# Rows of B and C copied to all partitions straight from SBUF, one row per load

## The chip, the cores and the metric

The kernel runs on all 8 cores of one Trainium2 chip. Each core takes two of the sixteen sequences and computes both layers for them; the cores exchange nothing. The metric is the device time of the slowest core in microseconds, as a median over several executions. Beside it stands one profiled execution, of which every duration below is read. The engines of a core are PE (matmul; PEld is its weight load), DVE (vector), ACT (activation functions), POOL (GpSimd) and SP, which computes nothing here and issues all DMA transfers from one instruction stream; SPq in a row is that stream. A core has 16 DMA engines.

## The reference, cut to what matters

Input is `x` of 16 sequences, each 256 steps of 256 channels, in float32. Layer 0 is a selective scan and a feed-forward block with ternary weights; layer 1 is a sliding-window attention (16 heads, window 64) and a second feed-forward block. Each of the four blocks ends in `x = layernorm(x + block(x))`. The change touches the selective scan alone:

```
x_dbl = einsum('bld,ed->ble', x, x_proj_w)          # 128 + 16 + 16 outputs
B = x_dbl[..., 128:144];  C = x_dbl[..., 144:160]   # 16 states each
delta = softplus(einsum(x_dbl[..., :128], dt_proj_w) + dt_proj_b)
h_t[d, n] = exp(delta[t, d] * A[d, n]) * h_{t-1}[d, n] + delta[t, d] * u[t, d] * B[t, n]
y[t, d]   = sum_n h_t[d, n] * C[t, n]  +  u[t, d] * D[d]
```

Channels `d` lie on partitions (two halves of 128) and time `t` along the free dimension. B and C depend on the state `n` and the time but not on the channel, so the row `B[:, n]` of 256 values (1 KB) is needed as an operand on all 128 partitions, and so is `C[:, n]`.

## The kernel before

The program is written by hand, engine by engine. `ORDER_TEXT` (lines 45 to 139) gives each engine the order of its pieces; a piece is named `sequence.stage.kind.number`. The stages are P (projections), S (scan), A (first feed-forward), B (attention) and C (second feed-forward). Each engine walks through its list in order and waits on semaphores inside a piece, so a late piece holds up everything behind it on its engine.

The 16 states of a sequence are handled in 8 pairs. For pair `n` of sequence `j`:

- `dbu` (line 471) multiplies `delta*u` by the two rows of B and writes a slot of `hs_slots` (4 slots). Ten pairs run on DVE, which reads B from PSUM, where PE spread the rows (`spread`, line 1079). Six run on POOL, which reads B from one of two SBUF slots `bs`. Those six are loaded by SP.
- `dA` (line 734) on ACT makes the decay factors in three PSUM banks.
- `state` (line 867) on DVE is the scan itself, one instruction per state.
- `prod` (line 488) multiplies both states by the two rows of C, from one of four SBUF slots `cs` (two of them are halves of `gate2`, so rows of the profile call them `gate`). Fourteen of the sixteen run on POOL, two on DVE. It waits for `c_in`, the semaphore of the C load.
- `sum` (line 1053) on PE transposes the result into the accumulating PSUM bank of `y` and frees the slot of `hs_slots` (semaphore `ys`).

The rows of B and C come from the projection `bcproj`. ACT copies them into SBUF (line 712): `bc_rows[j]` is `o_ch[0:32, j]`, with row `n` of B on partition `n` and row `n` of C on partition `16 + n`. On SP the piece `rows` waits for this copy and stores the 32 rows (32 KB) to a DRAM tensor `scratch` (line 624). Each piece `B` or `C` waits for that store (line 628) and for the slot to be free, and then one DMA reads a pair of rows from DRAM for each partition and writes it there (line 643): 256 KB written in all. There are 22 such loads, 6 of B and 16 of C. The last one is `1.S.C.7`.

SP's list also holds the weights: `raw.0` to `raw.2` (up, gate and down of the first feed-forward, 1 MB each), and `weight.0` to `weight.4` (qkv 768 KB, out 256 KB, and gate, up, down of the second feed-forward, 1 MB each). All go into the same hardware queue in the order of SP's list. PE's piece `0.B.k` waits for `weight.1` to `weight.4` (line 1030). PE's list has `1.S.sum.6 1.S.sum.7 0.B.turn.1 0.B.k` in this order: all of the attention, and all that follows, stands behind the last sum of the scan of sequence 1.

Of the kernel before, what the change touches and what calls it, by code (L numbers as in the profile page):

```python
# [4 lines left out]
F32 = mybir.dt.float32  # L5
# [6 lines left out]
P = 128  # L12
D = 256
DH = D // P
T = 256
TT = T // P

NS = 16
# [112 lines left out]
        0.C.norm.3.0 0.C.norm.3.1 1.C.norm.3.0 1.C.norm.3.1  # L131
    """,
    "sp": """
        0.P.rows 0.S.raw.0 0.S.B.2 0.S.C.0 0.S.C.1 0.S.C.2 0.S.weight.0 0.S.C.3 0.S.B.5 0.S.C.4 1.P.rows
        0.S.raw.1 0.S.C.5 1.S.B.1 1.S.B.3 0.S.C.6 0.S.C.7 0.S.raw.2 1.S.C.0 1.S.C.1 0.S.weight.1 1.S.C.2
        0.S.weight.2 1.S.B.5 1.S.C.3 1.S.C.4 1.S.C.5 0.S.weight.3 1.S.C.6 1.S.B.7 1.S.C.7 0.S.weight.4
        0.C.store.0 0.C.store.1 1.C.store.0 1.C.store.1
    """,
# [16 lines left out]
SLOTS_B, SLOTS_C = 2, 4  # L155
# [19 lines left out]
def build(nc, xT, params, xprojT, dtT, wupT, wgateT, wdownT, wqkvT, woutT, wgT2, wuT2, wdT2, out):  # L175
    SEQS = xT.shape[1] // T

    scratch = nc.dram_tensor("bc_rows", [SEQS, 2 * NS, T], F32, kind="Internal").ap()
    with ExitStack() as ctx:
        def sb(name, shape, dt=F32):  # L180
            return ctx.enter_context(nc.sbuf_tensor(name, shape, dt))
# [84 lines left out]
        bc_rows = [o_ch[0:2 * NS, j] for j in range(SEQS)]  # L266
# [27 lines left out]
        def sem(name):  # L294
            return ctx.enter_context(nc.semaphore(name))

        def sig(name, per):
            return Signal(sem(name), per)
# [21 lines left out]
        drm, bcm = sig("dr_made", 1), sig("bc_made", 1)  # L320
        drc, bch = sig("dr_copied", 1), sig("bc_copied", 1)
        btm, btc = sig("b_turned", 1), sig("b_turned_copied", 1)
        s_rows = [sem(f"bc_stored_{j}") for j in range(SEQS)]
        dtp = sig("dt_made", 1)
        sp = sig("softplus_steps", 2)
        lg = sig("softplus_logs", 1)
# [4 lines left out]
        b_in, c_in = ([sem(f"{name}_loaded_{n}") for n in range(slots)] for name, slots in  # L331
                      (("B", SLOTS_B), ("C", SLOTS_C)))
# [102 lines left out]
        def pieces(which, eng, piece, prepare=None):  # L435

            for j, stage, kind, *at in ORDERS[which]:
                if prepare and j == 0:
                    prepare((stage, kind, *at))
                if not shared(which, eng, j, stage, kind, *at):  # L440
                    piece(j, kind, *at)
# [5 lines left out]
        def shared(which, eng, j, stage, kind, *at):  # L447
# [23 lines left out]
            elif kind == "dbu":  # L471

                n, g = at[0], j * NP + at[0]
# [5 lines left out]
                if which == "dve":  # L479
                    eng.wait_ge(s_spread, B_SPREAD.index((j, n)) + 1)  # L480
                    rows = b_ps
                else:
                    k = B_LOADED.index((j, n))
                    eng.wait_ge(b_in[k % SLOTS_B], 16 * (k // SLOTS_B + 1))
                    rows = bs[k % SLOTS_B][:]
                eng.tensor_tensor(hs_slots[g % STATES], du[j][:].unsqueeze(1).broadcast_to([P, 2, DH, T]),  # L486
                                  rows.unsqueeze(2).broadcast_to([P, 2, DH, T]), ALU.mult).then_inc(dbu.sem, 1)
            elif kind == "prod":

                n, g = at[0], j * NP + at[0]  # L490
                scn.wait(eng, j, 2 * n + 2)
                eng.wait_ge(c_in[g % SLOTS_C], 16 * (g // SLOTS_C + 1))
                if j or n:
                    ch.wait(eng, j, n)
                eng.tensor_tensor(hs_slots[g % STATES], hs_slots[g % STATES],  # L495
# [2 lines left out]
            elif kind == "sizes":  # L498

                n = at[0]  # L500
# [39 lines left out]
            elif kind == "high2":  # L540

                n = at[0]
# [8 lines left out]
            elif kind == "low2":  # L551

                n = at[0]
# [40 lines left out]
        @block.sync  # L594
        def _(sp_):
            def load(dst, src, lot):
                sp_.dma_start(dst, src).then_inc(s_load[lot], 16)

            def rows_of(j):
                sp_.dma_start(x_ch[j][:], xT[:, j * T:(j + 1) * T].rearrange("(k p) t -> p k t", p=P)  # L600
                              ).then_inc(x_in[j], 16)

            rows_of(0)
            load(w_xp[:], xprojT.rearrange("(k p) e -> p k e", p=P), 0)
            load(w_dt[:], dtT, 1)
            load(par[:], params, 2)
            rows_of(1)
            weights = ((qkv_raw, wqkvT), (w_out, woutT), (w2_raw[0], wgT2), (w2_raw[1], wuT2), (w2_raw[2], wdT2))

            def piece(j, kind, *at):  # L610
                if kind == "raw":

                    n = at[0]
                    w, rows = ((wupT, DH), (wgateT, DH), (wdownT, EK))[n]
                    sp_.dma_start(w_raw[:, n, :].rearrange("p (k e) -> p k e", k=rows),
                                  w.rearrange("(k p) e -> p k e", p=P)).then_inc(s_raw[n], 16)
                elif kind == "weight":
                    n = at[0]
                    dst, w = weights[n]
                    load(dst[:], w.rearrange("(k p) e -> p k e", p=P), 4 if n == 0 else 3)  # L620
                elif kind == "rows":

                    bch.wait(sp_, j, 1)
                    sp_.dma_start(scratch[j], bc_rows[j]).then_inc(s_rows[j], 16)
                elif kind in ("B", "C"):

                    n = at[0]
                    sp_.wait_ge(s_rows[j], 16)
                    if kind == "C":
                        k = j * NP + n  # L630
                        slot, loaded, row = cs[k % SLOTS_C], c_in[k % SLOTS_C], NS
                        if k >= SLOTS_C:
                            ch.wait(sp_, (k - SLOTS_C) // NP, (k - SLOTS_C) % NP + 1)
                    else:
                        k = B_LOADED.index((j, n))
                        slot, loaded, row = bs[k % SLOTS_B], b_in[k % SLOTS_B], 0
                        if k >= SLOTS_B:
                            before, unit = B_LOADED[k - SLOTS_B]
                            dbu.wait(sp_, before, unit + 1)
                        if k == 1:  # L640
                            drm.wait(sp_, SEQS - 1, 1)
                            bcm.wait(sp_, SEQS - 1, 1)
                    sp_.dma_start(slot[:], scratch[j, row + 2 * n:row + 2 * n + 2].partition_broadcast(P)
                                  ).then_inc(loaded, 16)
                elif kind == "store":
                    t = at[0]
                    xn[3 + t].wait(sp_, j, 1)
                    sp_.dma_start(out[j * T + t * P:j * T + (t + 1) * P, :], x_tok[j][:, t]).then_inc(odma.sem, 16)

            pieces("sp", sp_, piece)  # L650
            odma.wait(sp_, SEQS - 1, 16 * TT)

# [607 lines left out]
```

## Time and profile before

| What | Value |
|---|---|
| Median of 3 runs | 186.66 us (186.16 to 187.27) |
| The profiled execution | 185.9 us |
| Its span, slowest core (core 6) | 184.2 us |
| Spans of the other cores | 180.4 to 183.7 us |
| Busy: PE, DVE, ACT, POOL | 151.6, 146.1, 125.0, 96.5 us |
| DMA on SP's queue | 8656 packets, 14.54 MB, 29.9% of 16 engines' span |
| HBM read and written | 13.94 MB and 0.59 MB |
| Chain that ended last | PE 55%, DVE 10%, POOL 10%, DMA 9% |

The span runs from the first to the last instruction of a core; the profiled time is 1.7 us longer than the span of the slowest core. "Busy" is the sum of an engine's instruction time. The chain that ended last is followed back from the last instruction, at each step to what released it. The scan fills the part up to about 84 us; the rest is attention and second feed-forward.

### The profile page before, as it was taken

The numbers are of one execution on the slowest core, as the hardware profiler recorded it, in microseconds if no ns is written. First come the engines' busy times: TensorE is split into PE (matmuls) and PEld (weight loads), VectorE is DVE, ScalarE is ACT, GpSimd is POOL, SyncE is SP. The second block draws the span as 40 slices with busy tenths as digits, with TensorE's granted clock in tenths as the row PEclk, the third lists the DMA queues.
The fourth block names the chain that finished last, engine by engine and source line by source line (L and its number), as shares of the span: only waits on it lengthen the run. The fifth ranks groups of instructions, "written<-read, shape, count | busy, mean of one in ns | idle before, by whom it ended". The sixth has DMA issues, their size and how long they took to land.

```text
span 184.2 us, 3315 instructions; the slowest of 8 cores (180.4 to 184.2 us)
## 1 busy us (share of the span) xinstructions
PE 151.6 (82%) x1122; PEld 132.4 (72%) x1122; DVE 146.1 (79%) x276; ACT 125.0 (68%) x323; POOL 96.5 (52%) x73
## 2 busy tenths in 40 slices
PE   7666382956969669675999999999999999999990
PEld 2335272935959568564997887877869989999990
DVE  0159998899797999987899889897896727478973
ACT  2179689998977469805889989989996642553100
POOL 7302999999899956992088401218910092200031
PEclk9999758585586969999999999999999999999997
DMA  5478989889637566000000000000000000000011
GB/s 126 92 240 198 280 169 214 170 195 334 221 132 196 206 76 209 0 0 0 4 0 2 2 4 0 4 0 0 0 5 0 4 2 0 4 0 0 4 52 62
DMA packets 8672, 14.74 MB, mean 80 GB/s; under 512 B 784, under 2 KB 4560, under 8 KB 8656
## 3 DMA queue, kind: packets, MB, share of 16 engines
q1 hardware_dynamic: 8656, 14.54, 29.9%
q8 instruction: 9, 0.15, 0.3%
q14 instruction: 7, 0.06, 0.1%
HBM read 13.94 MB, written 0.59 MB: 79 GB/s over the span
## 4 chain that ended last, share of the span: by engine, by line
PE 55%; DVE 10%; POOL 10%; DMA 9%; issue 8%; ACT 6%; POOLq 0%; SPq 0%; DVEq 0%; ACTq 0%
PE ps L1036 26%; PE ps L1138 8%; DMA w_raw<-wdownT 7%; PE ps L1185 6%; POOL hs L495 5%; PE ps L1210 3%; PE ps L1172 3%; PE ps L1174 3%; PE ps L1173 3%; DVE hs L873 2%; DMA w_xp<-xprojT 2%; PE ps L1066 2%; ACT ps L742 2%; DVE th L924 1%; POOL rstd L688 1%
## 5 line engine op out<-in xcount | busy, mean ns | idle before, releaser
L742 ACT ACTIVATE ps<-delta,A_neg 128x255 f32<-128x255 f32 x64 | 27.0, 461 | 6.4 <-DVE hs L873 5.8
L873 DVE TENSOR_TENSOR_SCAN hs<-ps,hs 128x512 f32<-128x512 f32 x24 | 28.4, 1208 | 0.7 <-ACT ps L742 0.5
L813 ACT ACTIVATE P<-ps,nb 128x128 f32<-128x128 f32 (+1 forms) x64 | 24.4, 411 | 1.2 <-DVE nb L976 1.0
L1066 PE MATMUL ps<-ident,hs 128*128 128x128 f32 x96 | 18.5, 357 | 6.7 <-POOL hs L495 6.5
L688 POOL TENSOR_TENSOR rstd<-var_eps,half_neg 128x2 f32<-128x2 f32 (+1 forms) x10 | 6.3, 634 | 32.9 <-DVE var_eps L896 32.7
L1066 PEld LDWEIGHTS ps<-ident,hs 128*128 128x128 f32 x96 | 15.6, 188 | 8.5 <-POOL hs L495 8.0
L538 POOL TENSOR_TENSOR Kx<-k_parts,head 128x1024 fp32r<-128x1024 f32 x6 | 11.4, 1896 | 18.4 <-DVE k_parts L948 13.8
L924 DVE SCALAR_TENSOR_TENSOR th<-th,ps 128x256 f32<-128x256 f32 x32 | 12.8, 413 | 8.6 <-ACT gate L771 7.6
L495 POOL TENSOR_TENSOR hs<-hs,cs 128x1024 f32<-128x1024 f32 x7 | 16.5, 2361 | 2.7 <-DVE hs L873 2.4
L976 DVE TENSOR_REDUCE nb<-ps 128x2 f32<-128x384 f32 (+1 forms) x24 | 13.9, 595 | 2.3 <-PE ps L1174 2.3
L486 POOL TENSOR_TENSOR hs<-du,bs 128x1024 f32<-128x1024 f32 x4 | 9.5, 2367 | 10.7 <-DVE hs L486 10.7
L813 ACT ACTIVATION_READ_ACCUMULATOR P<-ps,nb 128x1 f32 x64 | 14.3, 224 | 0.0
L1138 PE MATMUL ps<-w_down,h_lo 128*128 128x256 f32 x48 | 12.9, 293 | 1.5 <-DVE hid L931 1.4
L769 ACT ACTIVATE th<-ps 128x256 f32<-128x256 f32 x16 | 6.1, 382 | 11.6 <-PE ps L1036 10.5
L1185 PE MATMUL ps<-ident,P 128*128 128x128 f32 x96 | 13.2, 275 | 0.5 <-ACT PT L823 0.3
L1036 PE MATMUL ps<-x_lo,w_up 128*128 128x256 f32 x32 | 10.2, 335 | 3.5 <-DVE hid L931 3.4
L1138 PE MATMUL ps<-w_down,h_hi 128*128 128x256 f32 x48 | 12.3, 281 | 0.0
L1185 PEld LDWEIGHTS ps<-ident,P 128*128 128x128 f32 x96 | 10.9, 141 | 1.7 <-issue 1.3
L1172 PE MATMUL ps<-Kx,q_lo 128*128 128x384 f32 (+1 forms) x24 | 10.8, 450 | 0.0
L1090 PE MATMUL ps<-ident,b_tok 128*128 128x128 f32 x40 | 8.0, 336 | 3.2 <-DVE hs L486 1.9
L1138 PEld LDWEIGHTS ps<-w_down,h_lo 128*128 128x128 f32 x48 | 9.1, 189 | 1.9 <-issue 1.6
L495 POOL TENSOR_TENSOR hs<-hs,gate 128x1024 f32<-128x1024 f32 x4 | 10.0, 2490 | 0.7 <-POOL hs L495 0.3
(176 smaller groups left out, 534.0 us busy)
## 6 DMA issues: line engine op xcount, KB each, us to landing
cs<-bc_rows SPq DMA_DIRECT2D x8, 256.0 KB, 6.7
gate<-bc_rows SPq DMA_DIRECT2D x8, 256.0 KB, 6.8
bs<-bc_rows SPq DMA_DIRECT2D x6, 256.0 KB, 7.3
w_raw<-wupT SPq DMA_DIRECT2D x1, 1024.0 KB, 5.6
w_raw<-wgateT SPq DMA_DIRECT2D x1, 1024.0 KB, 7.8
w_raw<-wdownT SPq DMA_DIRECT2D x1, 1024.0 KB, 12.3
w_gate<-wgT SPq DMA_DIRECT2D x1, 1024.0 KB, 8.3
w_up<-wuT SPq DMA_DIRECT2D x1, 1024.0 KB, 7.0
```

The costliest lines, as they stand in the source:

```text
L495: eng.tensor_tensor(hs_slots[g % STATES], hs_slots[g % STATES], cs[g % SLOTS_C][:].unsqueeze(2).broadcast_to([P, 2, DH, T]), ALU.mult).the ...
L538: eng.tensor_tensor(Kx[:, u % 2], k_parts[:, u].bitcast(F32).unsqueeze(1).broadcast_to([P, HU, T]), head[:].unsqueeze(2).broadcast_to([P, ...
L742: last = act.activation(dA[g % len(dA)][:, h, 1:], delta[j][:, h, 1:], ACT.Exp, scale=A_neg[:, h, i:i + 1])
L813: last = act.activation(dst, bank(j, "B", kind, u, b)[:, n * wid:(n + 1) * wid], ACT.Exp, bias=nb[:, u % 2, q, h:h + 1], accum_out=den[:, ...
L873: dve.tensor_tensor_scan(flat, dA[(j * NS + i) % len(dA)].rearrange("p h t -> p (h t)"), flat, 0.0, ALU.mult, ALU.add).then_inc(scn.sem, 1)
L924: dve.scalar_tensor_tensor(m, m, 1.0, pb[:, 0:T], ALU.add, ALU.mult).then_inc(mmd[f].sem, 1)
L976: dve.tensor_reduce(nb[:, u % 2, q, h0:h0 + n], bank(j, "B", kind, u, b)[:, :n * wid].rearrange("p (n w) -> p n w", n=n), AX.X, ALU.max, n ...
L1036: last = nc.tensor.matmul(dst, l, r, start=n == 0, stop=n == len(pairs) - 1)
L1066: last = nc.tensor.matmul(y[:, t * D + h * P:t * D + (h + 1) * P], hs_slots[(j * NP + n) % STATES][:, m, h, t * P:(t + 1) * P], ident[:], ...
L1138: last = nc.tensor.matmul(pb[:, 0:D], l, r, start=q == 0 and n == 0, stop=q == EK // 2 - 1 and n == len(terms) - 1)
L1172: nc.tensor.matmul(dst, q_lo[:, u, q0:q0 + P], k_, start=True, stop=False)
L1185: last = nc.tensor.transpose(pb[:, n * P:(n + 1) * P], x, ident[:])
```

## The change

The store to DRAM, its semaphore and the piece `rows` go. Each piece `B` or `C` now waits for ACT's copy of the rows itself, and issues two DMAs in place of one: each reads one row, from one partition of SBUF, 128 times, and writes it to the 128 partitions of the slot. Both add 16 to the same semaphore, and the readers wait for 32 per use. In SP's list `raw.0` now stands first. The order of all other pieces is unchanged.

```
     "sp": """
-        0.P.rows 0.S.raw.0 0.S.B.2 0.S.C.0 ... 0.S.B.5 0.S.C.4 1.P.rows
-        0.S.raw.1 ...
+        0.S.raw.0 0.S.B.2 0.S.C.0 ... 0.S.B.5 0.S.C.4         0.S.raw.1 ...
...
-    scratch = nc.dram_tensor("bc_rows", [SEQS, 2 * NS, T], F32, kind="Internal").ap()
...
-        s_rows = [sem(f"bc_stored_{j}") for j in range(SEQS)]
...
-                    eng.wait_ge(b_in[k % SLOTS_B], 16 * (k // SLOTS_B + 1))
+                    eng.wait_ge(b_in[k % SLOTS_B], 32 * (k // SLOTS_B + 1))
...
-                eng.wait_ge(c_in[g % SLOTS_C], 16 * (g // SLOTS_C + 1))
+                eng.wait_ge(c_in[g % SLOTS_C], 32 * (g // SLOTS_C + 1))
...
-                elif kind == "rows":
-
-                    bch.wait(sp_, j, 1)
-                    sp_.dma_start(scratch[j], bc_rows[j]).then_inc(s_rows[j], 16)
                 elif kind in ("B", "C"):
 
                     n = at[0]
-                    sp_.wait_ge(s_rows[j], 16)
+                    bch.wait(sp_, j, 1)
...
-                    sp_.dma_start(slot[:], scratch[j, row + 2 * n:row + 2 * n + 2].partition_broadcast(P)
-                                  ).then_inc(loaded, 16)
+                    for m in range(2):
+                        sp_.dma_start(slot[:, m], bc_rows[j][row + 2 * n + m:row + 2 * n + m + 1]
+                                      .unsqueeze(1).broadcast_to([1, P, T])
+                                      ).then_inc(loaded, 16)
```

## Rows read from the trace of the kernel before

**Rows 1.** Chain of waits in order of time: start us, us, what.
```profile
19.47 2.33 POOL hs L495
...
31.92 12.31 DMA w_raw<-wdownT
...
52.46 2.33 POOL hs L495
...
84.24 0.67 PE ps L1105 x4
```

**Rows 2.** Busy time of each engine by stretch, granted clock, DMA share, GB/s.
```profile
8.00:20.00 12.00, 6.85 (x39) 4.71 (x38) 8.85 (x10) 9.97 (x27) 2.89 (x2) 1.00 0.82 217
20.00:40.00 20.00, 13.41 (x66) 11.94 (x66) 18.71 (x20) 18.09 (x30) 19.25 (x10) 0.66 0.89 191
75.00:84.00 9.00, 6.29 (x48) 5.63 (x48) 7.95 (x18) 2.49 (x6) 7.95 (x5) 1.00 0.00 0
84.00:184.20 100.20, 93.17 (x796) 83.39 (x796) 76.87 (x177) 64.81 (x213) 31.02 (x23) 0.99 0.02 7
```

**Rows 3.** Timeline of POOL, first and last products: start, duration, idle time before.
```profile
17.11 2.36 POOL L486 TENSOR_TENSOR hs<-du,bs 128x1024 f32<-128x1024 f32 x1 [10.70 <-DVE hs L486]
...
80.25 2.35 POOL L495 TENSOR_TENSOR th<-th,gate 128x1024 f32<-128x1024 f32 x1 [0.17 <-POOL hs L495]
```

**Rows 4.** Timeline of PE where the scan ends.
```profile
82.66 1.09 PE L1066 MATMUL ps<-ident,th 128*128 128x128 f32 x8 [1.25 <-POOL th L495]
84.24 0.66 PE L1105 MATMUL ps<-ident,x_tok 128*128 128x128 f32 x4 [0.49 <-DVE x_tok L902]
86.51 0.36 PE L1036 MATMUL ps<-x_hi,w_qkv_lo 128*128 128x256 f32 x1 [1.61 <-DVE x_lo L910]
```

**Rows 5.** DMA issues of SP: start us, us of issuing.
```profile
6.65 0.34 SPq L624 DMA_DIRECT2D bc_rows<-o_ch  x1
7.02 0.43 SPq L615 DMA_DIRECT2D w_raw<-wupT  x1
8.13 0.34 SPq L643 DMA_DIRECT2D bs<-bc_rows  x1
...
64.28 0.32 SPq L643 DMA_DIRECT2D gate<-bc_rows  x1
64.65 0.43 SPq L597 DMA_DIRECT2D w_down<-wdT  x1
```

**Rows 6.** DMA issues by tile: count, KB each, median us from issue to landing.
```profile
cs<-bc_rows SPq DMA_DIRECT2D x8, 256.0 KB, 6.7
...
w_raw<-wupT SPq DMA_DIRECT2D x1, 1024.0 KB, 5.6
...
out<-x_tok SPq DMA_DIRECT2D x4, 128.0 KB, 1.7
```

**Rows 7.** DMA packets in 7.47:7.75, the first row store (32 partitions to DRAM).
```profile
DMA packets 47, 0.03 MB, mean 117 GB/s; under 512 B 15, under 2 KB 47, under 8 KB 47
## 3 DMA queue, kind: packets, MB, share of 16 engines
q1 hardware_dynamic: 47, 0.03, 49.8%
```

**Rows 8.** The same in 177.12:177.56, a store of the output (128 partitions to DRAM).
```profile
DMA packets 136, 0.13 MB, mean 293 GB/s; under 512 B 10, under 2 KB 136, under 8 KB 136
...
q1 hardware_dynamic: 136, 0.13, 82.2%
```

**Rows 9.** The same in 59.2:60 (packets of 4 KB) and in 14:16 (B and C).
```profile
DMA packets 80, 0.32 MB, mean 404 GB/s; under 512 B 1, under 2 KB 1, under 8 KB 80
...
DMA packets 287, 0.52 MB, mean 260 GB/s; under 512 B 33, under 2 KB 33, under 8 KB 287
```

**Rows 10.** Who SP waited for: us in total, times, longest.
```profile
SPq L172 <- POOL hs L495: 26.1, 8, 7.8
...
SPq L643 <- DMA bc_rows<-o_ch: 3.6, 2, 2.9
```

More of the change, by code:

```diff
@@ L133 @@
     "sp": """
-        0.P.rows 0.S.raw.0 0.S.B.2 0.S.C.0 0.S.C.1 0.S.C.2 0.S.weight.0 0.S.C.3 0.S.B.5 0.S.C.4 1.P.rows
-        0.S.raw.1 0.S.C.5 1.S.B.1 1.S.B.3 0.S.C.6 0.S.C.7 0.S.raw.2 1.S.C.0 1.S.C.1 0.S.weight.1 1.S.C.2
+        0.S.raw.0 0.S.B.2 0.S.C.0 0.S.C.1 0.S.C.2 0.S.weight.0 0.S.C.3 0.S.B.5 0.S.C.4         0.S.raw.1 0.S.C.5 1.S.B.1 1.S.B.3 0.S.C.6 0.S.C.7 0.S.raw.2 1.S.C.0 1.S.C.1 0.S.weight.1 1.S.C.2
         0.S.weight.2 1.S.B.5 1.S.C.3 1.S.C.4 1.S.C.5 0.S.weight.3 1.S.C.6 1.S.B.7 1.S.C.7 0.S.weight.4
```

## The prediction

> **What bounds the kernel now.** I read the stretches first, then the chain of waits, then the DMA. From 84 us on PE is busy 93.17 of 100.20 us at a clock of 0.99 [rows 2]: that part is PE's, and no B or C row is used in it. Up to 84 us it is the scan: in 20 to 40 us POOL is busy 19.25, DVE 18.71 and ACT 18.09 of 20 us, so three engines share the bound. The chain confirms it: it runs through POOL's products (2.33 us each at 19.47 and at 52.46), once through a weight load (12.31 us), and leaves the scan at 84.24 us with the turn of the attention [rows 1]. No load of B or C lies on it. SP waited 3.6 us in all for the store of the rows, but 26.1 us for slots that POOL's products had to free [rows 10]: it issues loads early, and the slots hold it back, not DRAM. The loads take 6.7 us to land [rows 6], behind four slots of C, and are hidden.
>
> So the wait that the change removes costs nothing today. Whether the new loads stay hidden decides all.
>
> **What is removed.** Two stores of 32 KB and their waits. The first load of B is issued at 8.13 us in place of some 6.65 us [rows 5], but POOL's first use is at 17.11 us and waited for DVE, not for the load [rows 3]. Gain on the path: 0. HBM is read 22 x 256 KB = 5.8 MB less of 13.9 MB, which could help the weight load on the chain; that is weighed in a rival.
>
> **What is moved.** `raw.0` no longer stands behind the wait for ACT's copy; SP issues it some 3.5 us earlier, at about 3.3 us, behind the inputs that were issued ahead of it. It lands at 7.02 + 5.6 = 12.6 us now [rows 5, 6]. The x and projection loads are ahead in the queue, so the first matmul is not delayed. Gain or loss: 0, and the first B packets can start at about 11 us, when those of `raw.0` are through.
>
> **What is added.** 22 more issues of 0.32 to 0.34 us on SP [rows 5], about 7 us spread over the scan on a stream that idles over 26 us; hidden. The wait for ACT's copy of the rows replaces the wait for the store and is always earlier. The packets: a pair was 128 packets of 2 KB and becomes 256 of 1 KB. If the 16 engines could work on them at their own pace, that is 16 per engine at 46 ns, 0.74 us, about as before.
>
> **Where I expect the cost.** All 128 packets of a load read the same 1 KB of one partition. The trace before has no such load, but it has two stores that differ in how many partitions they read. A store of output reads 128 partitions; its packets of 1 KB fill 82.2% of 16 engines over 0.44 us, 5.79 us for 126 packets, 46 ns each [rows 8]. The store of the rows reads 32 partitions; its packets, as large and on the same way to DRAM, fill 49.8% of 16 engines over 0.28 us, 2.23 us for 32 packets, 70 ns each, or 65 ns with some 10 ns granted to each of the 15 tiny ones [rows 7]. With a quarter of the partitions a packet takes 1.4 to 1.5 times as long although fewer run at once. I read this as a limit on the source side: several engines read through one place, and it gives each a part. With a single source partition all 16 engines meet in one place, and the transfer is serial.
>
> Its pace: an engine alone moves 404 / 16 = 25.3 GB/s in 4 KB packets, 40.6 ns per KB [rows 9]. The lower end is 65 / 2 = 33 ns, as if pairs of engines had shared one place all through the store of the rows; the upper end is a whole packet of 46 ns [rows 8]. I take 40.6 ns, the pace of one stream without a packet's start. A pair of rows is 256 packets: 10.4 us (8.4 to 11.8). Today 22 pairs flow within the scan; in 14 to 16 us they move at 260 GB/s [rows 9], 1 us a pair. Were there no such limit at all, a pair costs that 1 us and the case is the rival below.
>
> The Trainium skill ("SBUF — State Buffer", section "Door 1: The DMA port swizzle") says the same of writes and of bandwidth in general: four neighbouring partitions, with the four 32 further on, share one of 16 ports, and a transfer within partitions 0..3 reached 27.6 GB/s. The store of the rows agrees in kind: 32 partitions would be 8 ports for 16 engines. By its 27 GB/s a packet is 38 ns and a pair 9.7 us; the total would be some 15 us below mine, by an estimate.
>
> **The sum.** The queue is first in, first out, and all loads and weights go through it. The slots no longer hold it back: with a load every 10 us and a product every 2.36 us, a slot is long free, and three or four loads always stand issued. So the load of C for the last pair lands after:
> - 11 us, start of the first B packets;
> - 22 x 10.4 = 228.7 us of B and C;
> - the weights among them (`weight.0`, `raw.1`, `raw.2`, `weight.1`, `weight.2`, `weight.3`: 5.24 MB), serial on the engines with them: 13 us at 404 GB/s [rows 9], 24 us at the 217 GB/s of 8 to 20 us [rows 2]; I take 16, since HBM now has little else to do;
> - about 1.5 us to land (a whole store of 128 KB takes 1.7 us [rows 6]).
>
> That is 257.2 us. Then come the last product on POOL, 2.35 us [rows 3], and the last sum on PE, 1.09 us, with 0.1 between [rows 3, 4]: 260.7 us. Then the attention's turn follows, at 84.24 us before [rows 4], with 184.2 - 84.24 = 100.0 us behind it: 360.7 us. Sequence 0's first feed-forward, which competed for PE and DVE in the scan, is done in the shadow of the loads. The last weight, issued right behind the last C load as before [rows 5], is needed by `0.B.k`, 2.3 us after the turn [rows 4]; at 404 GB/s its 1 MB takes 2.6 us from 256 us on, so it is just hidden; without that cover it costs 1 to 3 us. PE has little work for 250 us; in 20 to 40 us, at 13.41 us busy of 20, the granted clock was 0.66, in the stretch from 84 us on 0.99 [rows 2]. I expect the tail to begin at 1.2 GHz and add 3 us (0 to 6). Span 363.7 us; with the 1.7 us around the span 365.4, and with the profiled execution (185.9) 0.8 us below the median (186.66), 366 us.
>
> The ends: 33 ns, 13 us of weights and no clock loss give 366 - 43 - 3 - 3 = 317; 46 ns, 24 us and 6 us give 366 + 30 + 8 + 3 = 407.
>
> **The rivals.**
> - *Serial, but in one engine.* The DMA may not be spread over the engines, since its source has one partition. Then a row is 128 x 46 ns = 5.9 us on one engine, 44 rows 259 us: the upper end of the same range, told apart by the DMA share of the scan, near 1/16 instead of full. I hold this for a small part of the serial case, as the destination has 128 partitions.
> - *Partly parallel.* Engines drift apart in the queue, some at one row and some at the next with another source place, or the place serves two at a time. At half the price the B and C term falls by 114 us: 252 us. For it: the store of the rows lost only 1.4 to 1.5 times. Against it: neighbouring pairs lie in neighbouring partitions, and all engines start each load together. Chance 0.11, 200 to 317 us.
> - *Not slower: reads of one row go at the engines' pace.* Then a pair costs 0.74 us and HBM has 5.8 of 13.9 MB less to read. What is on the chain is the load of `w_raw<-wdownT`, 12.31 us [rows 1], against 5.6 for `raw.0` [rows 6]. Half of the difference is 3 us, and the chain then falls back to POOL's products: 186.7 - 3 = 183.7 us; 186.7 if those bound it anyway. This holds from the point at which the packets of one row overlap four wide or more (a pair in 2.6 us, about POOL's pace for a product). Against it stand the 65 ns of rows 7, which only a limit of DRAM writes could explain otherwise. Chance 0.09 faster, 0.04 unchanged. The Trainium skill ("DMA: Bandwidth & Descriptors", section "Where 436 GB/s comes from") speaks for this side: between SBUF and SBUF the fabric's 435 GB/s bind rather than the lower limit of HBM; by it a pair would take 0.6 us, an estimate.
> - *A little slower.* Reads overlap, but a doubled number of packets and issues delays a few products: 44 issues and 0.74 against 0.65 us a pair (256 KB at 404 GB/s [rows 9]), 1 to 4 us: 189 us. Chance 0.03.
>
> **How the numbers follow.** Serial 0.73, at 366 us, its own range 317 to 407; partly parallel 0.11; a little slower 0.03; unchanged 0.04; faster 0.09. Slower by over 0.5% (what a measurement of this kernel can tell from no change) is 0.87. The range for 8 in 10 takes in the serial case and most of the partly parallel one: 230 to 410 us.
>
> **What would show it.** In the profile after, loads of B and C with a first landing near 12 us, later 30 to 45 us because three or four stand in the queue; SP waiting no more for slots at once but POOL and DVE idle for them by 7 to 8 us per pair; DMA share near full from 11 to 256 us at about 25 to 30 GB/s; packets of 1 KB that take 10 times 46 ns or more; the attention's turn at about 260 us and 100 to 106 us behind it. Wrong it is if packets of B and C take 46 ns with 16 in flight and the turn stays near 84 us, or if a share near 1/16 shows one engine at work.

## The result and the profile after

The changed kernel takes 298.18 us (median of 4 runs, 297.64 to 298.86) against 186.41 us for the kernel before (4 runs, 185.89 to 187.27): 1.594 times as long, 95% interval 1.585 to 1.604. Its profiled execution took 297.64 us, with a span of 295.9 us on core 0. The forecast of a large loss came true, and the time lies within the stated range, but below the forecast of 366 us and even below the lower end of that forecast's own case, 317 us. Every time compared here is of undisturbed executions; of the kernel `e7_first_only` only one of four was undisturbed, and its time below is that one, while its trace is of another.

The page of the changed kernel (busy us with the share of the span; tenths in 40 slices; queue, packets, MB and share of 16 engines; DMA issues with median us to landing):

```profile
PE 162.1 (55%) x1122; PEld 140.4 (47%) x1122; DVE 146.2 (49%) x276; ACT 125.3 (42%) x323; POOL 94.0 (32%) x73
...
PEclk9995555557555557558559555599999999999999
DMA  6888788698778898888788886500000000000001
...
q1 hardware_dynamic: 11728, 14.47, 52.4%
...
HBM read 8.18 MB, written 0.52 MB: 29 GB/s over the span
...
L492 POOL TENSOR_TENSOR hs<-hs,cs 128x1024 f32<-128x1024 f32 x7 | 16.4, 2349 | 40.0 <-DMA cs<-o_ch 32.3
...
cs<-o_ch SPq DMA_DIRECT2D x16, 128.0 KB, 14.7
```

No engine does more work than before: DVE is busy 146.2 us against 146.1, POOL 94.0 against 96.5. PE's 162.1 us against 151.6 are the same 1122 matmuls at a lower granted clock (0.75 on the mean against 0.91). The engines wait. The products on POOL, line 492 now, stood idle 40.0 us before seven of them, 32.3 of these for a load of C; before, no load of B or C appeared in POOL's waits. The bytes on the queue are the same (14.47 MB against 14.54) and HBM is read 5.8 MB less, yet the queue's share of its 16 engines rose from 29.9% of 184 us to 52.4% of 296 us: 55 against 155 us of full work. So a packet now takes longer, 0.21 us on the mean against 0.10.

The same kernel in 93 to 99 us, a stretch with rows only; beside it the stretch from 20 to 180 us by engine:

```profile
DMA packets 183, 0.16 MB, mean 27 GB/s; under 512 B 27, under 2 KB 183, under 8 KB 183
```

```profile
20.00:180.00 160.00, 47.46 (x230) 42.19 (x230) 52.07 (x71) 48.93 (x83) 47.25 (x23) 0.57 0.82 65
```

With 16 engines some 83% busy the core moves 27 GB/s in 93 to 99 us, where the B and C loads of the kernel before moved 260 [rows 9]. Divided out, 1 KB leaves the source every 38 ns. From 20 to 180 us it is 65 GB/s, as weights and some faster moments are in it.

Where the scan ends (timelines of POOL, DVE and PE; start, us):

```profile
181.43 2.34 POOL L483 TENSOR_TENSOR th<-du,bs 128x1024 f32<-128x1024 f32 x1 [19.66 <-DMA bs<-o_ch]
...
190.17 2.37 POOL L492 TENSOR_TENSOR th<-th,gate 128x1024 f32<-128x1024 f32 x1 [2.88 <-DVE th L868]
```

```profile
187.76 2.33 DVE L868 TENSOR_TENSOR_SCAN th<-ps,th 128x512 f32<-128x512 f32 x2
```

```profile
192.12 0.41 PE L1133 MATMUL ps<-w_down,h_hi 128*128 128x256 f32 x1
...
195.94 0.66 PE L1100 MATMUL ps<-ident,x_tok 128*128 128x128 f32 x4 [1.08 <-DVE x_tok L897]
```

The turn of the attention starts at 195.94 us instead of 84.24 [rows 4], 111.7 us later. Behind it lie 295.9 - 195.94 = 100.0 us, as before. The whole loss is in the scan.

### The profile page after: what moved, and what is told of

Its sections match the earlier page's. It is cut to its first block, busy times and chain, and to the rows that moved or that the text cites. A ratio compares the mean times of both kernels' runs of the same rounds, so it can differ in the third digit from the quotient of the medians.

```text
span 295.9 us, 3335 instructions; the slowest of 8 cores (291.6 to 295.9 us)
## 1 busy us (share of the span) xinstructions
PE 162.1 (55%) x1122; PEld 140.4 (47%) x1122; DVE 146.2 (49%) x276; ACT 125.3 (42%) x323; POOL 94.0 (32%) x73
## 3 DMA queue, kind: packets, MB, share of 16 engines
q1 hardware_dynamic: 11728, 14.47, 52.4%
## 4 chain that ended last, share of the span: by engine, by line
SPq 53%; PE 33%; DMA 5%; issue 3%; DVE 3%; POOL 1%; ACT 1%; POOLq 0%; DVEq 0%
SPq L637 46%; PE ps L1031 15%; PE ps L1133 6%; SPq L594 5%; DMA bs<-o_ch 5%; PE ps L1180 4%; PE ps L1205 2%; SPq L612 2%; PE ps L1167 2%; PE ps L1169 2%; PE ps L1168 2%; PE ps L1008 1%; DVE h_lo L524 1%; PE ps L1100 1%; POOL rstd L683 1%
## 5 line engine op out<-in xcount | busy, mean ns | idle before, releaser
L1061 PE MATMUL ps<-ident,hs 128*128 128x128 f32 x96 | 22.2, 409 | 63.6 <-POOL hs L492 59.1
L1061 PEld LDWEIGHTS ps<-ident,hs 128*128 128x128 f32 x96 | 18.1, 214 | 66.9 <-POOL hs L492 62.2
L492 POOL TENSOR_TENSOR hs<-hs,cs 128x1024 f32<-128x1024 f32 x7 | 16.4, 2349 | 40.0 <-DMA cs<-o_ch 32.3
L1133 PE MATMUL ps<-w_down,h_lo 128*128 128x256 f32 x48 | 15.9, 343 | 16.5 <-POOL h_lo L524 14.3
L492 POOL TENSOR_TENSOR hs<-hs,gate 128x1024 f32<-128x1024 f32 x4 | 9.4, 2356 | 32.0 <-DMA gate<-o_ch 32.0
L1133 PEld LDWEIGHTS ps<-w_down,h_lo 128*128 128x128 f32 x48 | 11.2, 233 | 17.5 <-POOL h_lo L524 14.6
L751 ACT ACTIVATE x_hi<-ps 128x512 fp32r<-128x512 f32 x6 | 3.6, 598 | 33.1 <-PE ps L1100 32.9
L1133 PE MATMUL ps<-w_down,h_hi 128*128 128x256 f32 x48 | 15.0, 326 | 0.0
L501 ACT ACTIVATE w_down<-w_raw 128x2048 fp32r<-128x2048 f32 x1 | 1.9, 1909 | 30.6 <-DMA w_raw<-wdownT 30.6
L1031 PEld LDWEIGHTS ps<-x_lo,w_up 128*128 128x128 f32 x32 | 7.0, 219 | 16.5 <-DVE hid L926 16.5
L483 DVE TENSOR_TENSOR hs<-du,ps 128x1024 f32<-128x1024 f32 x8 | 9.6, 1205 | 8.0 <-PE ps L1085 8.0
## 6 DMA issues: line engine op xcount, KB each, us to landing
cs<-o_ch SPq DMA_DIRECT2D x16, 128.0 KB, 14.7
```

What stands on the lines that cost most here:

```text
L1031: last = nc.tensor.matmul(dst, l, r, start=n == 0, stop=n == len(pairs) - 1)
L1061: last = nc.tensor.matmul(y[:, t * D + h * P:t * D + (h + 1) * P], hs_slots[(j * NP + n) % STATES][:, m, h, t * P:(t + 1) * P], ident[:], ...
L1133: last = nc.tensor.matmul(pb[:, 0:D], l, r, start=q == 0 and n == 0, stop=q == EK // 2 - 1 and n == len(terms) - 1)
```

## The experiments

The theory (S): all 16 engines read one partition in one load, and the source serves them one after the other. The rivals: the doubled number of DMAs and packets (N); copies from SBUF to SBUF as such (W); one limit for all sources together (P). Times are medians where more than one execution counts; where a ratio has an interval, it is of the kernel's runs to those of the kernel before on the same chip.

**One row per load, but from DRAM.** The kernel before with this edit, and waits for 32:

```
-                    sp_.dma_start(slot[:], scratch[j, row + 2 * n:row + 2 * n + 2].partition_broadcast(P)
-                                  ).then_inc(loaded, 16)
+                    for m in range(2):
+                        sp_.dma_start(slot[:, m:m + 1], scratch[j, row + 2 * n + m:row + 2 * n + m + 1]
+                                      .partition_broadcast(P)).then_inc(loaded, 16)
```

> The kernel before with its store to DRAM, but each pair of rows loaded by two DMAs of one row, so 44 loads with packets of 1 KB, as in the changed kernel. Theory S (all 16 engines read one partition of SBUF and are served one after the other): the source is DRAM, so 187 us (185 to 190). Rival N (the doubled number of DMAs, issues and packets makes the loss): near 298 us, at least 230.

Measured: 185.85 us (a second execution 187.56), where the kernel before took 185.79 to 188.18 us on the same chip. Its issues by tile:

```profile
cs<-bc_rows SPq DMA_DIRECT2D x16, 128.0 KB, 6.8
```

The issues and the smaller packets cost nothing that shows; a row lands in 6.8 us where a pair took 6.7 [rows 6]. N falls.

**From SBUF, but from 128 partitions.** The changed kernel with the input as source (the rows of B and C are left out of the computation where they are loaded):

```
-                        sp_.dma_start(slot[:, m], bc_rows[j][row + 2 * n + m:row + 2 * n + m + 1]
-                                      .unsqueeze(1).broadcast_to([1, P, T])
-                                      ).then_inc(loaded, 16)
+                        sp_.dma_start(slot[:, m], x_ch[j][:, m]).then_inc(loaded, 16)
```

> The changed kernel, with every one-row load replaced by one of the same size from SBUF to SBUF whose source is 128 partitions (the input x, so B and C are left out of the computation where rows are loaded). Same 44 DMAs, same packets, no DRAM. Theory S: 187 us (184 to 190). Rival W (copies from SBUF to SBUF are slow whatever they read): near 298 us. Rival N: near 298 us.

Measured: 187.56 us, ratio 1.003 (0.988 to 1.019). Of its stretch from 12 to 70 us:

```profile
gate<-x_ch SPq DMA_DIRECT2D x14, 128.0 KB, 2.6
cs<-x_ch SPq DMA_DIRECT2D x12, 128.0 KB, 2.9
...
w_raw<-wdownT SPq DMA_DIRECT2D x1, 1024.0 KB, 6.4
```

Same number of DMAs, same packets, same route: the loss of 111 us is gone with the narrow source. W falls. The run answers a second question. Rows land in under 3 us and `raw.2` in 6.4 where it took 12.3 on the chain [rows 1], and still the kernel is not faster, as far as the interval tells (it leaves room for 1.2%, some 2 us). The loads of B and C had been hidden. The weight load stood on the chain of the kernel before, but in this run the chain holds no load at all. So a source without this limit would have brought little or no gain.

**Successive rows in other groups of partitions.** The changed kernel with the columns of the projection permuted, and PE's transposes of the rows and the columns it spreads adapted to it:

```
+def place(s):
+    return s % 8 * 4 + s // 8
...
-                        sp_.dma_start(slot[:, m], bc_rows[j][row + 2 * n + m:row + 2 * n + m + 1]
+                        sp_.dma_start(slot[:, m], bc_rows[j][place(row + 2 * n + m):place(row + 2 * n + m) + 1]
```

> The changed kernel with the 32 rows of B and C permuted over the partitions 0 to 31 (the columns of the projection are permuted): row s lies on partition s%8*4 + s//8, so successive rows are four partitions apart instead of one. Theory S with a limit per group of partitions: engines that run ahead in the queue read the next row from another group, so rows overlap; 235 us (200 to 270). Rival P (the limit is one for all partitions, or overlap comes only with the weights from DRAM): 298 us (294 to 302). With a limit per single partition: 298 us too, since successive rows have other partitions in both.

Measured: 240.17 us, ratio 1.292 (1.286 to 1.297). Its stretch from 20 to 120 us:

```profile
20.00:120.00 100.00, 40.98 (x230) 36.74 (x230) 52.50 (x71) 49.24 (x84) 47.53 (x22) 0.66 0.80 102
```

At the same DMA share (0.80 against 0.82) the queue moves 102 GB/s instead of 65. The same computation with the same 44 loads is 58 us faster by the numbers of the partitions alone. A limit for all partitions together would not do that, so P falls. Nor would a limit per single partition, since successive rows lie in different partitions in both kernels. It is one for a group.

**All rows in one group.** The changed kernel, every load from partitions 0 to 3 (wrong rows of B and C are used):

```
-                        sp_.dma_start(slot[:, m], bc_rows[j][row + 2 * n + m:row + 2 * n + m + 1]
+                        sp_.dma_start(slot[:, m], bc_rows[j][(2 * n + m) % 4:(2 * n + m) % 4 + 1]
```

> The changed kernel, with all 44 loads reading rows 0 to 3 in place of their own (the row number modulo 4; wrong rows of B and C are used where rows are loaded). All sources now lie in one group of four partitions. Theory G (what the changed kernel gained over a strictly serial queue came from two groups being read at once): 44 x 5.0 = 220 us of rows, the weights partly beside them, last landing at about 235 us, 347 us (335 to 360). Rival V (the gain came from the weights from DRAM that move beside the rows): 298 us (294 to 305).

Measured: 338.1 us, ratio 1.806 (1.788 to 1.823). Its stretch from 20 to 220 us, and its turn of the attention:

```profile
20.00:220.00 200.00, 46.16 (x230) 41.06 (x230) 50.59 (x70) 48.37 (x81) 47.81 (x23) 0.56 0.84 53
```

```profile
234.18 0.66 PE L1100 MATMUL ps<-ident,x_tok 128*128 128x128 f32 x4 [1.66 <-DVE x_tok L897]
```

Here the rows are serial, as the forecast had them, and the gap to the changed kernel is 39.9 us. The last row of C is issued at 211.21 us and lands 16.7 us later, at 227.9 us; in the changed kernel it is issued at 175.52 us and lands 11.5 us later, at 187.0 us. From 11 us on, where the forecast lets the rows start, that is 216.9 us for 44 rows, 4.93 us a row, about the pace of rows alone. It leaves nothing for the weights. The packets of 46 to 50 us show why:

```profile
DMA packets 369, 0.84 MB, mean 211 GB/s; under 512 B 29, under 2 KB 127, under 8 KB 369
```

Between 512 B and 2 KB lie 98 packets of rows, 25 GB/s, and beside them move 242 larger packets of weights. So the rows keep their pace although much of the engines' time goes to weights. V falls for the 40 us: those came from rows of different groups read at the same time.

**The transfers by themselves.** The kernel before with transfers behind its last store, each (in (e) each series) waited for:

```
+            put(dr[:], 0, [1, P, T])                                     # (a) one partition to 128
...
+            sp_.dma_start(rd_ch[:], src).then_inc(s_probe, 16)           # (b) 128 partitions to 128
...
+            sp_.dma_start(th[:, 0:1], xT[0:1, 0:T].partition_broadcast(P)).then_inc(s_probe, 16)   # (c) DRAM
...
+            for k in (1, 2, 4, 8, 16):                                   # (d) 8 KB of one partition to k
...
+            for parts in ((0, 1, 2, 3, 32, 33, 34, 35), (0, 4, 8, 12, 16, 20, 24, 28), (0, 4, 0, 4, 0, 4, 0, 4)):
+                for e, part in enumerate(parts):                         # (e) eight rows each
+                    put(h2[:, e], part, [1, P, T])
+                wait()
```

> The kernel before, with transfers measured by themselves behind its last store, each waited for before the next: (a) one row of 1 KB from one partition to 128 partitions; (b) 1 KB from each of 128 partitions to 128 partitions; (c) one row of 1 KB from DRAM to 128 partitions; (d) 8 KB of one partition to 1, 2, 4, 8 and 16 partitions; (e) eight rows to 128 partitions each, issued without waits between: from partitions 0-3 and 32-35, from 0, 4, 8, ... 28, and from 0 and 4 in turn. Theory S: (a) 128 x 38 ns + 1.5 = 6.4 us, (b) and (c) about 2 us; (d) 1.8, 2.1, 2.7, 3.9, 6.4 us; (e) about 41 us for the first, 15 to 30 us for the second, 22 to 35 us for the third. Rival W: (b) as slow as (a). Rival P: the three of (e) alike. The added time is left out of any comparison; total about 187 + 90 us.

SP's issues of (a), (b), (c) and the first of (d), from its timeline, and who SP waited for (total, times, longest):

```profile
183.81 0.57 SPq L661 DMA_DIRECT2D dr<-x_tok  x1
190.29 0.50 SPq L669 DMA_DIRECT2D rd_ch<-x_tok  x1
192.30 0.34 SPq L672 DMA_DIRECT2D th<-xT  x1
195.50 0.59 SPq L676 DMA_DIRECT2D w_down<-h  x1
```

```profile
SPq L669 <- DMA dr<-x_tok: 5.9, 1, 5.9
...
SPq L672 <- DMA rd_ch<-x_tok: 1.5, 1, 1.5
```

A row from one partition takes 190.29 - 183.81 = 6.5 us from its issue to the next; the same bytes from 128 partitions take 2.0 us, from DRAM 3.2 us. The expectations were 6.4, 2 and 2. The five transfers of (d), 8 KB of one partition to 1, 2, 4, 8 and 16 partitions, took 1.9, 2.3, 2.9, 4.0 and 6.3 us, where 1.8, 2.1, 2.7, 3.9 and 6.4 were expected. The last step adds 64 KB and 2.3 us, 28.5 GB/s: twice the destinations bring no higher rate.

Now the packets of (a) in 185 to 189 us, then of the three series of (e) in 214 to 253, 258 to 277 and 281 to 301 us:

```profile
DMA packets 111, 0.11 MB, mean 28 GB/s; under 512 B 0, under 2 KB 111, under 8 KB 111
...
q1 hardware_dynamic: 111, 0.11, 81.5%
...
DMA packets 1119, 1.03 MB, mean 26 GB/s; under 512 B 112, under 2 KB 1119, under 8 KB 1119
...
DMA packets 1085, 0.98 MB, mean 52 GB/s; under 512 B 126, under 2 KB 1085, under 8 KB 1085
...
DMA packets 1067, 0.97 MB, mean 48 GB/s; under 512 B 122, under 2 KB 1067, under 8 KB 1067
```

In (a), 81.5% of 16 engines over 4 us are 52.2 us for 111 packets: 470 ns each, where a packet of the output's store, read from 128 partitions, takes 46 [rows 8]. The source serves 28 GB/s to all engines together. Eight rows of partitions 0-3 and 32-35 go at 26 GB/s (41.3 us from the first issue to the last landing), eight rows of eight groups at 52 (22.8 us), and two groups in turn at 48 (24.3 us). So partitions 0-3 and 32-35 share one place, as the Trainium skill says of its ports ("SBUF — State Buffer", section "Door 1: The DMA port swizzle"), and its figure of about 27 GB/s per port agrees with the 26 to 28 read here. A limit for all partitions together falls here too. The mean over a series is at most about twice the rate of one group, and eight groups are hardly better than two. The slices of the second series (0.475 us each, from 258 us on) show when the rows overlap:

```profile
GB/s 34 24 22 24 95 88 41 60 50 39 91 108 52 60 32 39 24 39 67 86 88 52 52 58 65 54 45 67 43 63 56 65 52 54 52 30 24 26 26 24
```

The series was issued from 254.53 us on. Up to 259.9 us, while the first row is read, the rate is that of one group, although the next rows are already issued. Then it jumps.

**Only B straight from SBUF.** The kernel before, with the 12 rows of B as in the changed kernel and the 16 loads of C from DRAM:

```
+                    if kind == "C":
+                        sp_.dma_start(slot[:], scratch[j, row + 2 * n:row + 2 * n + 2].partition_broadcast(P)
+                                      ).then_inc(loaded, 16)
+                    else:
+                        for m in range(2):
+                            sp_.dma_start(slot[:, m], bc_rows[j][2 * n + m:2 * n + m + 1]
+                                          .unsqueeze(1).broadcast_to([1, P, T])).then_inc(loaded, 16)
...
```

> The kernel before, with the 6 loads of B alone taken straight from SBUF (12 rows) and the 16 loads of C still from DRAM. In the probe a row from one partition took 5.0 us and eight rows of two groups 23 to 24 us. Theory S: the queue carries 12 x 3 to 5 = 36 to 60 us of rows beside some 11 us of C and 16 us of weights, within a scan that had 56 us of loads; products wait for the loads queued behind B: 203 us (194 to 215). Rival H (a few slow loads hide behind the slots that are loaded early): 187 us (185 to 190).

Measured: 201.39 us, ratio 1.076 (1.063 to 1.088). Its POOL timeline has the waits:

```profile
20.46 2.34 POOL L486 TENSOR_TENSOR hs<-du,bs 128x1024 f32<-128x1024 f32 x1 [14.04 <-DMA bs<-o_ch]
...
51.94 2.34 POOL L495 TENSOR_TENSOR hs<-hs,gate 128x1024 f32<-128x1024 f32 x1 [7.56 <-DMA gate<-bc_rows]
```

The longest wait in the middle is for a load from DRAM, although only loads of B have a narrow source: it stood in the queue with rows of B ahead of it. About a quarter of the narrow loads (12 of 44) costs an eighth of the loss. Rival H falls.

**Only the first load straight from SBUF.** The kernel before, with `raw.0`, then the first B load from SBUF, then the store of the rows:

```
-        0.P.rows 0.S.raw.0 0.S.B.2 0.S.C.0
+        0.S.raw.0 0.S.B.2 0.P.rows 0.S.C.0
...
```

> The kernel before, with only the first load (0.S.B.2) straight from SBUF, raw.0 issued ahead of it and the store of the rows behind it; all 21 others from DRAM. It takes the one place where the store stands in front of something early. Theory: POOL's first product waited for DVE until 17.11 us, and two serial rows are through at about 18.3 us as in the changed kernel, so it starts 1 to 2 us late and the queue behind shifts by some 8 us, which the slots of C absorb partly: 188 us (186.5 to 190). Rival F (an earlier start of the loads helps the scan): 185 us (184 to 186).

Measured: 192.02 us, where the kernel before took 186.27 to 188.64 us. Rival F falls, and I missed the size: the upper end was 190. The timeline of SP and its waits:

```profile
8.29 2.72 SPq L624 DMA_DIRECT2D bc_rows<-o_ch  x1
18.80 0.83 SPq L652 DMA_DIRECT2D cs<-bc_rows  x2
```

```profile
SPq L652 <- DMA bc_rows<-o_ch: 13.0, 2, 7.8
```

I had counted the delay of the first product but not that the store, now behind two serial rows, lands only just before 18.80 us. The loads that need it start over 10 us later than in the kernel before, whose first was issued at 8.13 us [rows 5]; on the eight cores of the traced execution they start at 18.05 to 18.95 us. The time is of one execution and the trace of another, so I take from them the direction and the place, not the size.

## Why the prediction was right or wrong

- **What bounds the kernel, and that the removed wait was worth 0: right.** `e2_wide_source`, which has neither store nor narrow source, stands at 1.003.
- **The 44 issues and smaller packets at 0: right**, by `e1_dram_single`. SP never waited for a slot in the changed kernel, as forecast. But one issue now often took 4.9 us, so only some three rows stood in the queue and a row landed in 14.7 us, not in the 30 to 45 that I named.
- **That the source is the limit: right.** It was read from two stores [rows 7, 8]; the probe shows it directly. The variant with a single engine at work is out: the DMA share was 0.82, not near 1/16.
- **Its pace: 5% high, and near by luck.** I took 40.6 ns per KB, the pace of one engine's stream, between ends of 33 and 46; nothing in the trace before said that one place gives about what one engine moves. The one-group run has 216.9 us / 5632 packets = 38.5 ns. That term falls from 228.7 to 216.9 us: -12 us.
- **The weights, serial with the rows, 16 us: wrong.** They moved beside the rows in `e6_one_group`, at no cost that shows. With the 1.5 us to land, which the 216.9 already hold: -17.5 us.
- **A strictly serial queue: wrong, and this is the step that failed.** I gave overlap between rows a rival's chance of 0.11, on the ground that all engines start each load together. Rows of different groups did overlap, and `e6_one_group` puts a number to it, 227.9 - 187.0: -41 us. In the probe the overlap begins only behind the first row. That fits engines that start together and drift apart, those ahead reading the next row in another group; but the trace doesn't name the engine of a packet, so this part is argued and not shown.
- **From the last landing to the turn, 3.5 us and 3 us for the clock: 8.9 us measured.** That is 195.9 - 187.0: +2.4 us. The product of the last load of B started only at 181.43 us, so that product, both scans and the last feed-forward of sequence 0 lay behind it instead of in the shadow of the loads. The clock was low as I expected, but ahead of the turn and not behind it:

```profile
180.00:190.00 10.00, 3.33 (x14) 3.03 (x15) 4.91 (x3) 0.00 (x0) 5.87 (x3) 0.50 0.73 128
190.00:195.00 5.00, 4.86 (x28) 4.62 (x27) 2.11 (x9) 0.00 (x0) 2.96 (x2) 0.64 0.00 0
195.00:200.00 5.00, 2.44 (x19) 2.24 (x20) 4.35 (x12) 2.48 (x3) 0.81 (x2) 1.00 0.01 3
```

  The granted clock is 0.50, the lower of the two levels, in 180 to 190 us, after PE had been busy 47.46 of the 160 us from 20 to 180 us, and it is 1.00 from 195 us on; the 100.0 us behind the turn are unchanged. In `e6_one_group` the part behind the turn is 335.7 - 234.18 = 101.5 us.

366 - 12 - 17.5 - 41 + 2.4 = 298 us. The likeliest case had the right limit and the wrong schedule around it. The measured time lies in the range of the rival "partly parallel", one of whose two reasons, engines that drift apart, fits what the runs show. That the stated range holds it is due to that rival's share of the range, not to the likeliest case.

The rival of the faster outcome was mispriced as well. It gave 3 us for an earlier `raw.2`; with `raw.2` twice as fast (`e2_wide_source`) the kernel stayed where it was. The chain of waits named that load [rows 1], but without it the chain ran through ACT (16%) and DVE (15%) and was as long. Its price for a pair, 0.74 us, was out by more than ten times for these sources: two rows took 9.9 us in `e6_one_group`.

## What to carry to other kernels

Before a copy to all partitions is taken from SBUF instead of DRAM, ask how many groups of partitions its source touches: all 16 engines of the queue then share what one group gives, 26 to 28 GB/s here, and everything behind it in the queue waits too. A detour through DRAM that is hidden costs nothing, and removing it gained nothing here. In a queue of such loads the order of the source partitions is a setting of its own; it was worth 58 us one way and 40 us the other.

## What the runs showed of the hardware that I had not expected

- More groups than two bring hardly more: eight rows from eight groups took 22.8 us, from two groups in turn 24.3, from one group 41.3. This is a mean and no ceiling at each moment: single microseconds of the probe, 262.8 to 263.8 with eight groups and 282.9 to 283.9 with two, moved more than twice the 26 to 28 GB/s of one:

```profile
DMA packets 110, 0.10 MB, mean 99 GB/s; under 512 B 13, under 2 KB 110, under 8 KB 110
...
DMA packets 97, 0.08 MB, mean 83 GB/s; under 512 B 16, under 2 KB 97, under 8 KB 97
```

  Why the mean stays near two stays open. Only some three rows are in the queue at a time, which may be a cause. No run tried more than one queue.
- An issue on SP is held while the queue is full. Three issues from the changed kernel's chain of waits, start and us, against the 0.32 us of [rows 5]:

```profile
10.76 4.92 SPq L637
...
24.32 4.94 SPq L637
...
93.99 4.92 SPq L612
```

4.9 us is the time of one row, so the issue seems to wait for one row to drain; the last of the three is a load of weights that pays the same. The probe agrees: in the one-group series the first two issues took 0.5 and 0.6 us, the third 2.3, and each from the fourth on 4.9 us; in the series of eight groups, where a row is through in less time, they took 2.0 to 2.4 us from the fifth on. A stream of long loads thus looks like SPq in the chain (53% of it here) although SP has nothing to do.
